# State space scan and mixture of experts: in the last batch, TensorE makes the B product of each unit's fourth chunk

**Trace summary.** The page is one execution under the profiler, slowest core; times in us unless marked ns, Lnnn a source line. Parts: engine busy times, 40 slices in busy tenths (PEclk is TensorE's granted clock), DMA queues, the critical chain, the costliest instruction groups (busy, mean ns, idle before and its releaser), DMA issues. The chain is left out here.

```text
span 533.2 us, 7038 instructions
## 1 busy us (share of the span) xinstructions
PE 441.3 (83%) x2192; PEld 322.3 (60%) x2192; DVE 495.0 (93%) x474; ACT 372.6 (70%) x806; POOL 423.3 (79%) x221
## 2 busy tenths in 40 slices
PE   6989998789889999988994868988778645776896
PEld 5858666556656667655653655866657534765664
DVE  3779879999989999899999999999999999999994
ACT  1463756767987856576898966769988756885550
POOL 1025648999966658899977999997889999999992
PEclk9985999999999999999997999999998886868998
DMA  8628502565427990437006710002003512000003
GB/s 275 257 86 323 206 0 100 210 236 167 168 101 297 309 361 31 139 138 252 26 2 247 246 41 0 21 20 80 1 22 98 219 35 85 20 1 0 21 1 98
DMA packets 21332, 65.85 MB, mean 124 GB/s; under 512 B 2768, under 2 KB 3024, under 8 KB 19120
## 3 DMA queue, kind: packets, MB, share of 16 engines
q1 hardware_dynamic: 18192, 56.50, 30.3%
q0 software_dynamic: 2256, 8.13, 4.2%
q10 hardware_dynamic: 848, 0.79, 0.5%
HBM read 53.22 MB, written 12.19 MB: 123 GB/s over the span
## 5 line engine op out<-in xcount | busy, mean ns | idle before, releaser
L519 POOL TENSOR_TENSOR st<-st,cb 128x1024 f32<-128x1024 f32 x127 | 298.0, 2365 | 41.0 <-DVE st L830 31.9
L830 DVE TENSOR_TENSOR_SCAN st<-dA,st 128x1024 f32<-128x1024 f32 x128 | 290.2, 2277 | 4.3 <-ACT dA L620 4.0
L620 ACT ACTIVATE dA<-dl,ch 128x255 f32<-128x255 f32 x512 | 212.6, 465 | 64.5 <-DVE st L830 64.0
L1048 PE MATMUL yp<-cst,st 128*128 128x128 f32 x1024 | 137.6, 288 | 22.6 <-POOL st L519 22.6
L1048 PEld LDWEIGHTS yp<-cst,st 128*128 128x128 f32 x1024 | 123.5, 150 | 36.4 <-POOL st L519 29.5
L819 DVE TENSOR_TENSOR st<-wp,bb 128x1024 f32<-128x1024 f32 x104 | 124.8, 1200 | 2.5 <-DMA bb<-bc_by_state 1.2
L1045 PE MATMUL mp<-wg,xnt 128*128 128x512 f32 x128 | 60.1, 615 | 4.8 <-DVE ur L864 2.3
L1045 PE MATMUL mp<-shared,yd 128*128 128x256 f32 (+1 forms) x224 | 61.7, 429 | 1.1 <-DVE gt L1029 0.8
L1045 PE MATMUL mp<-shared,xgt 128*128 128x512 f32 x120 | 54.5, 597 | 2.8 <-DVE yr L1021 2.3
L510 POOL TENSOR_TENSOR st<-wsb,bb 128x1024 f32<-128x1024 f32 x24 | 56.8, 2367 | 0.0
L1045 PE MATMUL mp<-xnt,wu 128*128 128x256 f32 x224 | 50.5, 380 | 1.6 <-DVE fg L1029 1.6
(11 more groups left out here) (124 smaller groups left out, 400.6 us busy)
## 6 DMA issues: line engine op xcount, KB each, us to landing
shared<-in_exp_w SPq DMA_DIRECT2D x15, 1024.0 KB, 5.2
cb<-bc_by_state SPq DMA_DIRECT2D x16, 512.0 KB, 6.6
bb<-bc_by_state SPq DMA_DIRECT2D x15, 512.0 KB, 4.8
tokens_by_expert<-xr POOLq DMA_DIRECT2D x1, 3840.0 KB, 12.9
xg<-tokens_by_expert SPq DMA_DIRECT2D x15, 256.0 KB, 5.8
ebr<-in_exp_b SPq DMA_DIRECT2D x15, 256.0 KB, 6.0
expert_rows<-yr SPq DMA_DIRECT2D x15, 256.0 KB, 2.0
shared<-in_x SPq DMA_DIRECT2D x8, 256.0 KB, 8.4
```

The lines of the kernel that those rows point to most:

```text
L519: nc.gpsimd.tensor_tensor(st[:, q % R_STATE, :], st[:, q % R_STATE, :], cb[:, c * CW:(c + 1) * CW], ALU.mult).then_inc(cm_done, 1)
L620: last = nc.scalar.activation(dA[q % 2][:, n * STEPS + 1:(n + 1) * STEPS], dl[:, i % R_DELTA, 1:STEPS], ACT.Exp, scale=ch[:, j, at:at + 1])
L830: nc.vector.tensor_tensor_scan(st[:, q % R_STATE, :], dA[q % 2][:, :], st[:, q % R_STATE, :], 0.0, ALU.mult, ALU.add).then_inc(scan_done, 1)
L1048: return nc.tensor.matmul(o, src, ident, is_transpose=True, start=start, stop=stop, skip_group_check=True)
```

**Old kernel.**

| what | value |
| --- | --- |
| time, median of 3 runs | 535.85 us (535.49 to 537.41) |
| time of the profiled execution | 534.96 us |
| its span, first to last instruction | 533.2 us |
| VectorE busy | 495.0 us, 93% |
| TensorE busy | 441.3 us, 83% |
| GpSimd busy | 423.3 us, 79% |
| ScalarE busy | 372.6 us, 70% |
| mean granted TensorE clock | 0.933 of full speed |

**Computes.**

```python
proj = xn @ W_in.T;  u, gate = split(proj)
u = silu(causal_conv4(u) + conv_b)
dt, B, C = split(u @ Wx.T);  each of them RMS-normed
delta = softplus(dt @ Wdt.T + dt_bias)
for t in range(256):                               # per batch, channel d, state n
    state = exp(delta[t] * A) * state + (delta[t] * u[t]) * B[t]
    y[t] = sum_n(state * C[t])
y = (y + u * D) * silu(gate)
out = x + (y @ W_out.T) * silu(expert_rows(xn))    # one expert of 8 per token
```

**Patch.** In the last batch the fourth chunk of each unit (q % 4 = 3, q >= 96; eight chunks) gets its B product from TensorE. The channel factor w = delta u is transposed by TensorE (WT) and copied to SBUF by ScalarE (WA); B is transposed once (BT, BC), and ScalarE makes eight 128x128 diagonal matrices of its columns (BD) over the place of the chunk's B rows in `bb`. Four matmuls of 128x256 outputs then write w B into the PSUM buffer `dA` that held the decay before; the decay of these chunks goes to SBUF, into what was the experts' bias buffer. After such a scan VectorE clears the four first columns of `dA` again. GpSimd makes the second chunk's product in 20 units instead of 24: unit 12 and, in the last batch, units 27, 30 and 31 go to VectorE. The table AT is written anew; a part of it is shown.

```diff
@@ -49,6 +49,7 @@
 
 R_STATE, R_U, R_DELTA, R_YD = 6, 12, 4, 16
 POOLED = 1
+CROSSED = {3: (3,)}
 PRODUCT_AHEAD = 3
 
 
@@ -89,12 +90,12 @@
 SUM = 2
 
 
-POOLED_UNITS = (1, 3, 4, 5, 6, 8, 10, 11, 12, 13, 14, 16, 17, 18, 19, 21, 22, 23, 24, 26, 27, 29, 30, 31)
-B_LOAD_AT = ((26, 28, 29, 29), (29, 30, 27, 29), (30, 31, 27, 31))
+POOLED_UNITS = (1, 3, 4, 5, 6, 8, 10, 11, 13, 14, 16, 17, 18, 19, 21, 22, 23, 24, 26, 29)
+B_LOAD_AT = ((28, 28, 29, 31), (26, 31, 31, 26), (31, 29, 29, 29))
...
-    "OP": (117, 126),
-    "OR": (124,),
+    "OP": (121, 125),
+    "OR": (122,),
+    "BT": (89,),
+    "BC": (92,),
+    "BD": (95,),
+    "WT": (94, 100, 111, 117),
+    "WA": (97, 103, 112, 120),
...
     BANK[_t], BEFORE_IN_BANK[_t], _had[_b] = _b, _had[_b], _t
 
 
+def crossed(q):
+
+    return q % CH in CROSSED.get(q // (CH * JT), ())
+
+
+def on_tensor(chunks):
+
+    return sum(map(crossed, range(chunks)))
+
+
 def pooled(q):
 
-    return q % CH == POOLED and q // CH in POOLED_UNITS
+    return q % CH == POOLED and not crossed(q) and q // CH in POOLED_UNITS
 
 
 def b_loads(b, c):
...
@@ -290,6 +312,9 @@
         xgt = sb("xgt", [P, KT, P])
         ebr = sb("ebr", [P, 2, HID])
         yr = sb("yr", [P, HID])
+        bt = sb("bt", [P, TB, STATES])
+        wt = (xgt[:, :, :].rearrange("p (u t) c -> p u t c", u=2), yr[:, :].rearrange("p (u t c) -> p u t c", u=2, t=TB))
+        decay = ebr[:, :, :].rearrange("p s h -> p (s h)")
         fg = sb("fg", [P, TB, HID])
         xr = sb("xr", [P, TB, HID])
 
...
@@ -360,6 +386,10 @@
         def state(q):
             return st[:, q % R_STATE, :].rearrange("p (n t) -> p n t", n=NC)
 
+        def diagonal(c):
+
+            return bb[:, c * CW:(c + 1) * CW].rearrange("p (t n s) -> p t n s", t=TB, n=NC)
+
         def bank(task):
             if task in SPARE_BANKS:
                 return {"wp": wp, "yp": yp, "dA0 low": dA[0][:, 0:2 * STEPS], "dA0 high": dA[0][:, 2 * STEPS:4 * STEPS],
@@ -404,7 +434,11 @@
                 sp.wait_ge(s_bc, 16 * (b + 1))
                 last = CH * JT * b - CH + c
                 if which == 0:
-                    if b:
+                    if c in CROSSED.get(b, ()):
+                        return
+                    if b and crossed(last):
+                        sp.wait_ge(px_done, on_tensor(last + 1))
+                    elif b:
                         sp.wait_ge(wb_done, on_vector(last + 1))
                     if b and c == POOLED:
                         sp.wait_ge(pb_done, on_gpsimd(last + 1))
...
@@ -559,6 +593,8 @@
                         if p:
                             pool.wait_ge(wp_done, p)
                             pool.wait_ge(pb_done, on_gpsimd(2 * CH * p))
+                        if (p - 1) // BP in CROSSED:
+                            pool.wait_ge(filled["WT"], p - BP * min(CROSSED))
                         nc.gpsimd.tensor_tensor(wsb[:, :], pair(dl, p, R_DELTA), pair(ur, p, R_U), ALU.mult).then_inc(w_done, 1)
                     if t[0] == "SC":
 
@@ -613,11 +649,20 @@
                     act.wait_ge(delta_half, 1)
                 elif c == 0:
                     act.wait_ge(delta_done, i // 2 + 1)
-                if q >= 2:
+                home = dA[q % 2]
+                if crossed(q):
+                    home = decay
+                    act.wait_ge(decay_cleared, 1)
+                    before = [k for k in range(q) if crossed(k)]
+                    if before:
+                        act.wait_ge(scan_done, before[-1] + 1)
+                elif q >= 2:
                     act.wait_ge(scan_done, q - 1)
+                    if crossed(q - 2):
+                        act.wait_ge(px_cleared, on_tensor(q - 1))
                 for n in range(NC):
                     at = V_A + NC * c + n
-                    last = nc.scalar.activation(dA[q % 2][:, n * STEPS + 1:(n + 1) * STEPS], dl[:, i % R_DELTA, 1:STEPS],
+                    last = nc.scalar.activation(home[:, n * STEPS + 1:(n + 1) * STEPS], dl[:, i % R_DELTA, 1:STEPS],
                                                 ACT.Exp, scale=ch[:, j, at:at + 1])
                 last.then_inc(exp_done, 1)
 
@@ -655,6 +700,23 @@
             def softplus_second_half():
 
                 softplus_out(1, spx_done, spe_done, spl_done)
+
+            def diagonals(b, c):
+
+                last = CH * JT * b - CH + c
+                act.wait_ge(freed["BT"], list(CROSSED).index(b) + 1)
+                if crossed(last):
+                    act.wait_ge(px_done, on_tensor(last + 1))
+                elif c == POOLED:
+                    act.wait_ge(pb_done, on_gpsimd(last + 1))
+                    act.wait_ge(wb_done, on_vector(last + 1))
+                else:
+                    act.wait_ge(wb_done, on_vector(last + 1))
+                for tt in range(TB):
+                    for n in range(NC):
+                        at = NC * c + n
+                        made = nc.scalar.activation(diagonal(c)[:, tt, n, :], ident, ACT.Copy, scale=bt[:, tt, at:at + 1])
+                made.then_inc(diag_done, 1)
 
             def table(name):
 
...
+                        nc.scalar.activation(bt[:, :, :], m[:, 0:TB * SSM].rearrange("p (t s) -> p t s", t=TB)[:, :, RANK:RANK + STATES],
+                                             ACT.Copy).then_inc(freed["BT"], 1)
+                    if t[0] == "WA":
+                        if n < 2:
+                            act.wait_ge(freed["E"], ETILES)
+                            act.wait_ge(s_ys, 16 * ETILES)
+                        else:
+                            act.wait_ge(px_done, on_tensor(2 * CH * (t[1] - 1)))
+                        nc.scalar.activation(wt[t[1] % 2], m.rearrange("p (u t c) -> p u t c", u=2, t=TB),
+                                             ACT.Copy).then_inc(freed["WT"], 1)
                     if t[0] == "XS":
                         b = t[1]
                         if b >= 1:
                             act.wait_ge(freed["XM"], b)
                             act.wait_ge(filled["D"], BP * b)
                             act.wait_ge(s_bc, 16 * b)
+                            if b - 1 in CROSSED:
+                                act.wait_ge(filled["BT"], list(CROSSED).index(b - 1) + 1)
                         nc.scalar.activation(sq[:, :], m[0:SSM, 0:STEPS], ACT.Square).then_inc(sq_done, 1)
                         nc.scalar.activation(nt[:, :], m[0:SSM, 0:STEPS], ACT.Copy).then_inc(freed["X"], 1)
                     if t[0] == "XP":
...
@@ -820,6 +897,22 @@
                                         bb[:, c * CW:(c + 1) * CW].rearrange("p (n t) -> p n t", n=NC),
                                         ALU.mult).then_inc(wb_done, 1)
 
+            def clear_decay():
+
+                nc.vector.memset(decay.rearrange("p (n t) -> p n t", n=NC)[:, :, 0:1], 0.0).then_inc(decay_cleared, 1)
+
+            def crossed_scan(q):
+
+                dve.wait_ge(exp_done, q + 1)
+                dve.wait_ge(px_done, on_tensor(q + 1))
+                dve.wait_ge(nsum_done, q - R_STATE + 1)
+                nc.vector.tensor_tensor_scan(st[:, q % R_STATE, :], decay, dA[q % 2][:, :], 0.0,
+                                             ALU.mult, ALU.add).then_inc(scan_done, 1)
+                if q + 2 < CHUNKS and not crossed(q + 2):
+                    dve.wait_ge(scan_done, q + 1)
+                    nc.vector.memset(dA[q % 2][:, :].rearrange("p (n t) -> p n t", n=NC)[:, :, 0:1], 0.0
+                                     ).then_inc(px_cleared, 1)
+
             def scan(q):
 
                 dve.wait_ge(exp_done, q + 1)
@@ -948,12 +1041,17 @@
                 if 0 <= q < CHUNKS:
                     if q == 0:
                         product(0)
-                    scan(q)
+                    if crossed(q):
+                        crossed_scan(q)
+                    else:
+                        scan(q)
+                    if q == CH * JT * min(CROSSED) - CH:
+                        clear_decay()
                     if q == 0:
                         normalise(TT - 1)
                         product(1)
                         first_w(1, delta_done, wp_done)
-                    if q + 2 < CHUNKS and not pooled(q + 2):
+                    if q + 2 < CHUNKS and not pooled(q + 2) and not crossed(q + 2):
                         product(q + 2)
                     if q == CHUNKS - 1:
                         last_c()
@@ -1073,9 +1171,25 @@
                 for _ in range(count):
                     mm(yp[:, 0:2 * P], ident, cst[:, 0:2 * P], True, True)
 
+            def products(q):
+
+                i, c = divmod(q, CH)
+                pe.wait_ge(diag_done, ordinal(("BD", i // JT, c)) + 1)
+                pe.wait_ge(freed["WT"], i // 2 - BP * min(CROSSED) + 1)
+                pe.wait_ge(scan_done, q - 1)
+                o = dA[q % 2][:, :].rearrange("p (n t) -> p n t", n=NC)
+                for n in range(0, NC, 2):
+                    for tt in range(TB):
```

(44 more changed lines are left out.)

**Forecast.** VectorE was taken to bound the last batch; 6.0 - 1.0 (clears) - 1.2 (unit 12) - 1.2 (last wait) = 2.6 us gained, so 535.85 - 2.6 = 533.3 us, 8 in 10 between 530.3 and 537.5 us.

**Effect.** Slower: a run takes 1.1% more time than it did.

| | before | after |
| --- | --- | --- |
| time, median of 8 runs each | 536.78 us (535.31 to 538.44) | 541.88 us (539.87 to 546.82) |
| profiled execution, its span | 534.96 us, 533.2 us | 540.17 us, 538.3 us |
| VectorE busy | 495.0 us | 499.0 us |
| TensorE busy | 441.3 us | 462.4 us |
| GpSimd busy | 423.3 us | 413.5 us |

The ratio is 1.0106 (95% interval 1.0071 to 1.0142): the change makes the kernel 1.1% slower.

The account below looks back on a forecast made before the run.

Parts of the forecast that it names:

- by little, about a microsecond either way: Stages outside the last batch: the new table was to move them by about a microsecond either way.
- VectorE bounds the last batch, and five products of 1.2 us leave it, 6.0 us: Last batch: eight products go to TensorE, three come back from GpSimd, so VectorE gains 6.0 us.
- Seven clears for about 1.0 us: Last batch: VectorE clears four columns behind seven scans, 0.1 to 0.2 us each, about 1.0 us added.
- Unit 12's product on VectorE again, 1.2 us: Second batch: unit 12's product returns to VectorE from GpSimd, adding 1.2 us.
- One new wait of 1.2 us before the last scan: Chunk 127: TensorE's product ends at 521.1 us, the scan could start at 519.9, so about 1.2 us of waiting.
- In the other chunks TensorE's products fit: Last batch: for most chunks TensorE's 1.9 us of matmuls fits in about 3.5 us before the scan needing it.
- "A few tenths" of exponentials behind ScalarE's eight diagonals: Last batch: exponentials queued behind ScalarE's eight diagonals may add a few tenths of a us.
- The strongest other side named: Last batch: TensorE late in most of eight chunks, 8 us lost against 3.8 gained, 540 us; chance of slower 0.17.

Follow-up runs that it names:

- three other kernels with the crossing and its table: The changed kernel with steps 1 to 8 restored (534.87 us), everything before step 88 restored (538.86 us), or GpSimd held back (538.21 us).
- The changed kernel without the crossing: The changed kernel and its table, with the last batch's eight fourth-chunk products back on VectorE and their decay in PSUM: 548.23 us, ratio 1.0219.

**Why the prediction was wrong.**

The forecast was 533.3 us and a gain of 2.6; measured were 541.88 us, 5.1 slower than before.

The step that failed is the sentence that the new table should move the other stages "by little, about a microsecond either way". It had no row under it. The main cause of the outcome is in that table: in the first eight steps GpSimd's tensor operations were placed beside VectorE's small routing operations. The same eight steps alone, put into the kernel before, made it 4.8 us slower (541.72 us, ratio 1.0085). Put back alone in the changed kernel, they made it 7 us faster (534.87 us, ratio 0.9962). And with GpSimd merely held back until the routing's first part was over, the changed kernel took 538.21 us and the kernel before with the new eight steps 537.52 us. So about 4 us are the collision itself, shown by runs. By the traces nothing else of those eight steps is left: from the first scan to that of chunk 16 both held kernels take as long as the kernel before (within 0.1 us), where the same kernels without the wait take 4.7 and 4.3 us more. The 3.3 us between the held changed kernel and the one with the old eight steps (538.21 and 534.87 us) are no cost of these steps as far as their traces show: of the 2.5 us between the two traces 2.1 arise behind chunk 112, where the programs are the same. One B product of TensorE there took 3.75 us in the first and 1.96 in the second.

How it works, by the trace: a routing operation with two inputs in SBUF that takes 0.22 us alone took 2.21 and 2.27 us while GpSimd ran its product over 1024 elements, and ended within 0.1 us behind it. A reduction, which has one input, took 0.22 us in the middle of such a product of GpSimd, in the kernel before with the new eight steps. The large scans and B products, which have one input in PSUM, kept their 2.28 and 1.20 us on average beside GpSimd. The Trainium skill says the same, in "SBUF — State Buffer", section "Who interferes with whom": a VectorE instruction with two SBUF inputs contends with a GpSimd instruction that reads SBUF. The same page of the Trainium skill adds, in "Summary: rules for kernel authors", that the second of the two to issue blocks until the first is finished; the trace agrees, with those 2.21 us, and all four long operations had started behind GpSimd's. The section "Who interferes with whom" of the Trainium skill also counts copies among the operations that can take the ports VectorE shares with GpSimd; here too a copy of 128x64 took 1.24 us where it took 0.22 alone.

A second step failed too: in the last batch, whose eight products went to TensorE, the forecast had 3.8 us gained (6.0 less 1.0 for clears and 1.2 for one wait), and the trace shows 0.7 us lost. Mainly it lacks waits of VectorE for TensorE, 4.2 us of new ones where one of 1.2 was in the sum. That explains why no gain is seen; the loss of 5.1 us is about that of the first eight steps, 4.8.

The kernel before had the sign of the first in its own profile, and the forecast did not use it. An operation of the routing, 59.10 in VectorE's timeline, took 2.18 us beside a product of GpSimd and ended 0.08 us behind it:

```profile
...
59.10 2.18 DVE L885 TENSOR_TENSOR fg<-fg 128x64 f32<-128x64 f32 x1
...
58.84 2.36 POOL L519 TENSOR_TENSOR st<-st,cb 128x1024 f32<-128x1024 f32 x1 [0.36 <-DVE st L830]
...
```

The routing's other operations of this kind and shape took 0.22 to 0.27 us there. In the changed kernel two operations of this earlier group took 1.05 and 2.27 us.

The other steps, one by one:

- VectorE bounds the last batch, and five products of 1.2 us leave it, 6.0 us: right, a little less in size. A product takes 1.2 us as before, but what follows it starts 1.13 us behind its start, so that five are worth 5.6 us; a scan with its decay in SBUF takes 2280 ns beside 2276.
- Seven clears for about 1.0 us: too small. A clear is 0.06 us, but the next product starts 2.42 us after the scan's start and not 2.20, so 0.22 to 0.23 each, 1.6 us.
- Unit 12's product on VectorE again, 1.2 us: right. Between chunks 44 and 48 the changed kernel falls back from 5.4 to 6.6 us behind.
- One new wait of 1.2 us before the last scan, because TensorE makes the last product behind an output product of 5.3 us: right, 1.24 us in the trace of the changed kernel and 1.24 or 1.25 in those of the three other kernels with the crossing and its table.
- In the other chunks TensorE's products fit: right for six of seven, with one wait of 1.36 us. Missed was what else waits in TensorE's program behind these products. VectorE waited 1.8 us for output products and 1.2 us for sums. All waits from chunk 96 on were 5.5 us beside 1.3 before, so 4.2 were added and 1.2 were in the sum.
- "A few tenths" of exponentials behind ScalarE's eight diagonals: not seen. From chunk 96 to the last scan no wait of VectorE in this trace was for ScalarE.
- So the last batch, in the traces, gains 5.6 us and loses 1.6 for the clears, 4.2 in new waits and about 0.5 in small delays between VectorE's other instructions: 0.7 us slower from chunk 96 to 127, as the scans show.

The strongest other side named, TensorE late in most of the eight chunks, did not come about: two of eight scans waited for it. Without TensorE's products, but with the same table and GpSimd's twenty products, the kernel took 548.23 us beside 541.88, so TensorE's products are not the cause of the loss. That they gain over the kernel before is not shown: with everything before step 88 as before the kernel took 538.86 us beside 536.91. With only the first eight steps as before it took 534.87 us, 2.0 less than before and near the forecast gain of 2.6, but that doesn't confirm the sum: its trace gained 1.6 us from chunk 96 to 127, where the other's, with the same programs there, lost 2.2. The first had the upper clock level in the stretch from 460 to 480 us (1.00, the other 0.88).

**What to carry to other kernels.**

A change that comes with a new order of the work is two changes; forecast and time them apart, and read the new order for pairs of VectorE and GpSimd instructions side by side, however small the VectorE ones are. The sign in a profile is not a wait but an instruction whose busy time is many times that of others of its shape. A chain of small VectorE operations with two SBUF inputs belongs where GpSimd is idle, or GpSimd is to be held back by a wait: here 2 us operations became 0.2 us ones again. When an in-order engine is given work on the critical path, count also what was behind that work in its program.

**What was not expected of the hardware.**

- A small operation is held up as long as a larger one: a scan over 128x8 elements took 1.97 us and a subtraction over 128x8 took 2.27 us beside GpSimd, both 0.17 us alone, while operations over 128x64 took up to 2.27 us.
- In the changed kernel's trace the first scan started 2.2 us late, although the instructions up to it are the same. From 34 us on TensorE's first matmuls of delta took 1.19 and 1.06 us, and 0.67 and 0.59 us in the kernel before; at the lower level of the clock (1.2 GHz) beside the upper (2.4 GHz), behind the same 0.92 us of waiting for VectorE; the mean granted clock from 20 to 40 us was 0.84 beside 0.89. The changed kernel without the crossing, with the same start, had 0.66 and 0.59 us, and the held changed kernel had 0.67 and 0.59, so this is a difference between executions that the change alone does not make. The kernel before with the new eight steps had the late start in both its traces, with GpSimd's wait and without, and none of the three traces with the old ones, the kernel before's included; whether these steps make it likelier is open. Single traces so differ by 2 us before the first chunk.
